# A flamingo decoder block: second attention's layer norm in feature halves, and work moved around its waits

## The edit

- Layer norm of `delta`: it stays on 128 partitions, of which 64 hold the first 128 features of the tokens and 64 the others; the statistics of the halves are joined by copies across the partitions. The normalised `delta` is centred (with a sum taken along in the same instruction) while POOL takes the root, and the centred `x + beta` is made earlier, during the attention's chunks 3 to 6. What PE transposes comes out of one addition, in one transpose instead of two; the statistics of the new `x` are taken after that.
- The bias products of `delta` come behind the last value product, and one `keep_clock` there goes; `KEEP` is 4 instead of 6.
- The exponent and the clip of the last chunk are done in two halves.
- The blocks of the low part of the queries are made on DVE instead of POOL, and the passes of the first score step are in another order.
- Value and key steps of the projections, and copies on ACT, change places; loads of the first expert weights wait for a later score step.

```diff
-VALUES_AT = {3: (2,), 4: (3,), 6: (4,), 7: (5,), 9: (6,), 10: (7,), 11: (8,)}
+VALUES_AT = {3: (2,), 4: (3,), 5: (4,), 6: (5,), 8: (6,), 9: (7,), 10: (8,)}
...
+BESIDE = (3, 4, 5, 6)
+KEEP = 4
...
-                    sp.wait_ge(s1_done, 3 * i - 1)
+                    sp.wait_ge(s1_done, 3 * i + 2)
...
-            pool.wait_ge(q1_split, 1)
-            for o in range(KC):
-                pool.tensor_tensor(qb_lo[:, o], q1_lo[:, o, :].unsqueeze(1).broadcast_to([P, HR, S]),
-                                   eye4[:, :].unsqueeze(2).broadcast_to([P, HR, S]), ALU.mult).then_inc(qbl_ready, 1)
-            inverse_root(3)
-            pool.wait_ge(var_ready, 6)
+            pool.wait_ge(var_ready, 4)
+            pool.tensor_tensor(rstd3[:, :], var3[:, :], mhalf[:, 0:1], ALU.pow).then_inc(rstd_ready, 1)
+            pool.wait_ge(var_ready, 5)
...
+            values1_out(2)
+            keys1_high(1)
             act.preload_act_table(ACT.Exp)
-            keys1_high(1)
-            values1_out(2)
...
-            keys1_high(4)
             for o in range(KC):
                 act.wait_ge(q1_done, o + 1)
                 act.activation(q1_hi[:, o, :], ps[4 + o][:, 0:S], ACT.Identity, bias=bq1[:, o:o + 1]).then_inc(q1_ready, 1)
+            keys1_high(4)
...
-                act.activation(p[:CH, c % PSETS], psum[:CH, b:b + 2, 0:KC * QR], ACT.Exp,
-                               bias=e_bias[:, c:c + 1], scale=e_scale[:, c:c + 1]).then_inc(exp1_done, 1)
+                for r0, r1 in ((0, 2),) if c < NC - 1 else ((0, 1), (1, 2)):
+                    act.activation(p[:CH, c % PSETS, r0:r1], psum[:CH, b + r0:b + r1, 0:KC * QR], ACT.Exp,
+                                   bias=e_bias[:, c:c + 1], scale=e_scale[:, c:c + 1]).then_inc(exp1_done, 1)
...
+            values1(4, 0, 1)
             for m in range(2):
                 pe.wait_ge(zq_ready, m + 1)
                 for j in range(2):
                     mm = pe.transpose(psb[ZT_BANKS[m]][:, j * P:(j + 1) * P], zq[:, (2 * m + j) * P:(2 * m + j + 1) * P], identb[:, :])
                 mm.then_inc(zt_done, 1)
-            values1(4, 0, 1)
+            values1(4, 1, 2)
...
-            values1(4, 1, 2)
             keys1(4)
+            values1(5, 0, 1)
...
-            values1(5)
+            values1(5, 1, 2)
...
+                passes = [(o, m) for o in range(KC) for m in range(3)]
+                if c == 0:
+                    passes = [(0, 0), (0, 1), (1, 0), (1, 1), (0, 2), (1, 2)]
+                for o, m in passes:
+                    k, qq = ((k1_hi, qb_hi), (k1_lo, qb_hi), (k1_hi, qb_lo))[m]
...
-                for j in range(H1 // HR):
+                for j in (0, 2, 1, 3):
                     o, r1 = divmod(j, 2)
+                    if c == NC - 1 and j == 1:
+                        pe.wait_ge(p1_ready, NC + 1)
...
-                if c == NC - 1:
-
-                    pe.wait_ge(k1_lo_ready, 2 * NSB)
-                    pe.wait_ge(bv1_ready, 1)
-                    delta([ones[:1, :TP]], lambda c, cols: bo[:1, cols], True, False)
-                    delta([bv1_cols[:, j, :] for j in range(H1 // HR)], lambda c, cols: wo1[:, c, cols], False, False)
                 values1_product(c)
+            pe.wait_ge(k1_lo_ready, 2 * NSB)
+            pe.wait_ge(bv1_ready, 1)
+            delta([ones[:1, :TP]], lambda c, cols: bo[:1, cols], True, False)
+            delta([bv1_cols[:, j, :] for j in range(H1 // HR)], lambda c, cols: wo1[:, c, cols], False, False)
 
             second = w2[:, 0, :, :].rearrange("p k n -> p (k n)")
-            pe.wait_ge(exp1_done, NC)
+            pe.wait_ge(exp1_done, NC + 1)
             pe.wait_ge(w2_in[0], 32)
-            keep_clock(1, 0, second)
...
-            columns_of_tokens(4)
+            pe.wait_ge(xn_ready, 4)
+            pe.transpose(ps[4][:, 0:P], xs[:, :], ident[:, :]).then_inc(xt_done, 1)
...
-            dve.wait_ge(l1_in, 16)
-
-            ch.link(dve.tensor_scalar(rs[:, :], rs_raw[:, :], 0.0, 0.3, ALU.max, ALU.min))
-            ch.link(dve.tensor_tensor(rs2[:, :], rs[:, :], rs[:, :], ALU.mult))
-            dve.tensor_scalar(gamma[:, :], gamma[:, :], gate[:TP, 1:2], rs[:, 0:1], ALU.mult, ALU.mult)
-            dve.scalar_tensor_tensor(out=x_beta[:, :], in0=beta[:, :], scalar=gate[:TP, 1:2], in1=x[:, :],
-                                     op0=ALU.mult, op1=ALU.add)
-            keys1_low(4)
+            def query_blocks(to, src, o):
+
+                return dve.tensor_tensor(to[:, o], src[:, o, :].unsqueeze(1).broadcast_to([P, HR, S]),
+                                         eye4[:, :].unsqueeze(2).broadcast_to([P, HR, S]), ALU.mult)
+
             for o in range(KC):
                 dve.wait_ge(q1_ready, o + 1)
+                query_blocks(qb_hi, q1_hi.bitcast(F32), o).then_inc(qbh_ready, 1)
                 ins = dve.scalar_tensor_tensor(out=q1_lo[:, o, :], in0=ps[4 + o][:, 0:S], scalar=bq1[:, o:o + 1],
                                                in1=q1_hi[:, o, :].bitcast(F32), op0=ALU.add, op1=ALU.subtract)
-            ins.then_inc(q1_split, 1)
+            ch.link(ins)
             for o in range(KC):
-                dve.tensor_tensor(qb_hi[:, o], q1_hi[:, o, :].bitcast(F32).unsqueeze(1).broadcast_to([P, HR, S]),
-                                  eye4[:, :].unsqueeze(2).broadcast_to([P, HR, S]), ALU.mult).then_inc(qbh_ready, 1)
+                query_blocks(qb_lo, q1_lo, o).then_inc(qbl_ready, 1)
+            keys1_low(4)
+
+            def beside_attention(n):
+
+                if n == 0:
+                    dve.wait_ge(l1_in, 16)
+                    ch.link(dve.tensor_scalar(rs[:, :], rs_raw[:, :], 0.0, 0.3, ALU.max, ALU.min))
+                    dve.tensor_tensor(rs2[:, :], rs[:, :], rs[:, :], ALU.mult)
+                    dve.tensor_scalar(gamma[:, :], gamma[:, :], gate[:, 1:2], rs[:, 0:1], ALU.mult, ALU.mult)
+                elif n == 1:
+                    ch.link(dve.scalar_tensor_tensor(out=x_beta[:, :], in0=beta[:, :], scalar=gate[:TP, 1:2], in1=x[:, :],
+                                                     op0=ALU.mult, op1=ALU.add))
+                elif n == 2:
+                    ch.link(dve.bn_stats(stats[:, :], x_beta[:, :]))
+                    ch.link(dve.bn_aggr(mv[:, :], stats[:, :]))
+                else:
+                    for k in range(2):
+                        dve.tensor_scalar(xc[k * TP:(k + 1) * TP, :], x_beta[:, k * P:(k + 1) * P], mv[:, 0:1], None, ALU.subtract)
 
...
+                if c in BESIDE:
+                    beside_attention(BESIDE.index(c))
+                for r0, r1 in ((0, 2),) if c < NC - 1 else ((0, 1), (1, 2)):
+                    dve.wait_ge(exp1_done, c + r1 if c == NC - 1 else c + 1)
+                    part_p = p[:CH, c % PSETS, r0:r1]
+                    dve.tensor_scalar(part_p, part_p, E_LO, E_HI, ALU.max, ALU.min).then_inc(p1_ready, 1)
...
-            halves = [(d[:TP, k * P:(k + 1) * P], slice(k * TP, (k + 1) * TP)) for k in range(2)]
-            for to, rows in halves:
-                ins = dve.tensor_scalar(to, dc[rows, :], -1e4, None, ALU.mult)
+            ch.link(dve.tensor_scalar(d[:, :], dc[:, :], -1e4, None, ALU.mult))
+            ch.link(dve.copy_predicated(d[:, :], fin[:, :], delta))
+
+            swap = ((slice(0, TP), slice(TP, P)), (slice(TP, P), slice(0, TP)))
+
+            def split_statistics(src):
+
+                ch.link(dve.bn_stats(st2[:, 0:6], src))
+                for to, of in swap:
+                    ins = dve.tensor_copy(st2[to, 6:12], st2[of, 0:6])
+                ch.link(ins)
+                ch.link(dve.bn_aggr(mv2[:, :], st2[:, :]))
+
+            split_statistics(d[:, :])
+            dve.tensor_scalar(var3[:, :], mv2[:, 1:2], rs2[:, 0:1], 1e-5, ALU.mult, ALU.add).then_inc(var_ready, 1)
+
+            ch.link(dve.scalar_tensor_tensor(out=d[:, :], in0=d[:, :], scalar=mv2[:, 0:1], in1=gamma[:, :],
+                                             op0=ALU.subtract, op1=ALU.mult, accum_out=dsum[:, 0:1]))
+            for to, of in swap:
+                ins = dve.tensor_copy(dsum[to, 1:2], dsum[of, 0:1])
             ch.link(ins)
-            for to, rows in halves:
-                ins = dve.copy_predicated(to, fin[rows, :], delta[rows, :])
+            ch.link(dve.tensor_scalar(dmean[:, :], dsum[:, 0:1], dsum[:, 1:2], 1.0 / H, ALU.add, ALU.mult))
+            ch.link(dve.tensor_scalar(dc[:, :], d[:, :], dmean[:, 0:1], None, ALU.subtract))
+            dve.wait_ge(rstd_ready, 4)
+            dve.scalar_tensor_tensor(out=xs[:, :], in0=dc[:, :], scalar=rstd3[:, 0:1], in1=xc[:, :],
+                                     op0=ALU.mult, op1=ALU.add).then_inc(xn_ready, 1)
+            dve.wait_ge(xn_ready, 4)
+            split_statistics(xs[:, :])
+            dve.tensor_scalar(var2[:, :], mv2[:, 1:2], 1e-5, None, ALU.add).then_inc(var_ready, 1)
+            for k in range(2):
```

(52 more changed lines are left out.)

## What the kernel has to compute

```python
def _layernorm(x, axis=-1, eps=1e-05):
    m = jnp.mean(x, axis=axis, keepdims=True)
    v = jnp.var(x, axis=axis, keepdims=True)
    return (x - m) / jnp.sqrt(v + eps)
...
        q = _nan_clean(proj(hs, Wq, bq, S))
        k = _nan_clean(proj(at, Wk, bk, T))
        v = _nan_clean(proj(at, Wv, bv, T))
...
        scores = jnp.clip(scores, -50.0, 50.0)
        probs = jax.nn.softmax(scores, axis=-1)
...
        ctx = jnp.einsum('bhst,bhtd->bhsd', probs, v)
        ctx = ctx.transpose(0, 2, 1, 3).reshape(B, S, H)
        delta = _nan_clean(ctx @ Wo.T + bo)
        rs = jnp.clip(residual_scale, 0.0, RES_SCALE_MAX)
        delta = rs * delta
        mu = delta.mean(axis=-1, keepdims=True)
        var = jnp.mean((delta - mu) ** 2, axis=-1, keepdims=True)
        delta = (delta - mu) / jnp.sqrt(var + EPS_LN) * ln_gamma + ln_beta
...
        logits = flat @ router_w + router_b        # then top 6 of 32 experts, and 2 shared ones
...
    x = x + jnp.tanh(g_xattn[0]) * _L0_xattn_ref(_layernorm(x, axis=-1), ...)
    x = x + jnp.tanh(g_ffn[0]) * _L0_ffn_ref(_layernorm(x, axis=-1), ...)
    x = x + jnp.tanh(g_xattn[1]) * _L1_xattn_ref(_layernorm(x, axis=-1), ...)
    x = x + jnp.tanh(g_ffn[1]) * _L1_ffn_ref(_layernorm(x, axis=-1), ...)
```

## The kernel as it stood

| | before |
|---|---|
| median of 3 runs | 194.51 us (194.36 to 195.66) |
| the profiled execution's own time | 193.15 us |
| its span on the slowest core | 191.0 us |
| spans of the 8 cores | 188.4 to 191.0 us |
| mean granted TensorE clock of the cores | 0.997 to 1.000 |
| busy, PE / DVE / ACT / POOL | 180.1 / 120.0 / 93.0 / 41.4 us |

### Its profile

How to read it: one execution, slowest core, us unless ns; L and a number is a source line. 1 busy time by engine, 2 the same in 40 slices (tenths; PEclk the granted TensorE clock), 3 DMA queues, 4 the chain that set the end, 5 groups by cost and what they waited for, 6 DMA issues and landing times.

```text
span 191.0 us, 3662 instructions; the slowest of 8 cores (188.4 to 191.0 us)
## 1 busy us (share of the span) xinstructions
PE 180.1 (94%) x1471; PEld 133.1 (70%) x1471; DVE 120.0 (63%) x321; ACT 93.0 (49%) x143; POOL 41.4 (22%) x47
## 2 busy tenths in 40 slices
PE   7999979989999999999999997999989989999993
PEld 7588755558877898989989776778867644235661
DVE  0577887499979978858732576776533465784202
ACT  3582647098857677757716237335967200111220
POOL 0017987368810430000500100012000002000000
PEclk9999999999999999999999999999999999999999
DMA  6899999200000692989239993076554075000000
GB/s 150 229 278 335 325 316 189 65 2 5 0 0 0 139 284 73 322 249 322 97 101 266 289 325 97 0 188 136 148 185 117 3 188 217 2 3 0 0 3 12
DMA packets 16652, 27.04 MB, mean 142 GB/s; under 512 B 849, under 2 KB 11979, under 8 KB 16252
## 3 DMA queue, kind: packets, MB, share of 16 engines
q1 hardware_dynamic: 16202, 26.49, 47.7%
q10 hardware_dynamic: 434, 0.32, 0.9%
HBM read 26.75 MB, written 0.06 MB: 140 GB/s over the span
## 4 chain that ended last, share of the span: by engine, by line
PE 70%; DVE 12%; ACT 6%; issue 4%; POOL 4%; DMA 2%; DVEq 0%
PE psum L803 10%; PE psum L700 8%; PE psum L1073 6%; PE psum L1048 6%; PE psum L816 5%; PE psum L980 5%; PE psum L750 4%; PE psum L880 4%; PE psum L764 3%; PE psum L991 3%; PE psum L894 2%; DMA w_raw<-in_w_kv 2%; PE psum L833 2%; PE psum L723 2%; PE psum L1059 2%
## 5 line engine op out<-in xcount | busy, mean ns | idle before, releaser
L803 PE MATMUL psum<-probsT,v 125*128 125x224 f32 x96 | 22.7, 363 | 0.1
L453 POOL TENSOR_TENSOR k_r<-k_var,minus_half 125x4 f32<-125x4 f32 x12 | 14.1, 1175 | 20.8 <-DVE k_var L1170 20.7
L803 PEld LDWEIGHTS psum<-probsT,v 125*128 125x128 f32 x96 | 16.3, 190 | 1.7 <-issue 0.9
L750 PE MATMUL psum<-kT_hi_lo,qT_hi 128*112 128x500 f32 x48 | 17.0, 405 | 0.2 <-DVE s_max L1214 0.2
L700 PE MATMUL psum<-w_hi,ctx_hi 128*125 128x512 f32 x40 | 16.9, 423 | 0.0
L580 ACT COPY probsT<-psum 125x448 f32<-125x448 f32 x17 | 9.0, 532 | 15.6 <-PE psum L816 15.5
L1214 DVE CUSTOM_DVE_ANT_0 probs<-psum,mask 112x500 f32<-112x500 f32 x24 | 15.8, 674 | 1.4 <-issue 1.4
L700 PE MATMUL psum<-w_lo,ctx_hi 128*125 128x512 f32 x40 | 15.8, 395 | 0.0
L700 PE MATMUL psum<-w_hi,ctx_lo 128*125 128x512 f32 x40 | 15.8, 395 | 0.0
L442 POOL TENSOR_TENSOR rstd<-var,minus_half 64x1 f32<-64x1 f32 x4 | 2.4, 599 | 58.2 <-DVE var L1104 58.2
L655 ACT ACTIVATE p<-psum,m_exp_bias,m_exp_scale 125x896 f32<-125x896 f32 x12 | 13.0, 1099 | 4.1 <-PE psum L980 4.1
(11 more groups left out here) (226 smaller groups left out, 398.3 us busy)
## 6 DMA issues: line engine op xcount, KB each, us to landing
e_w<-in_e_w SPq DMA_DIRECT2D x10, 512.0 KB, 6.4
e_w<-in_e_w SPq DMA_DIRECT2D x6, 768.0 KB, 12.4
wq<-in_L_Wq SPq DMA_DIRECT2D x1, 2048.0 KB, 15.0
wo<-in_L_Wo SPq DMA_DIRECT2D x4, 512.0 KB, 8.1
e_b<-in_e_b SPq DMA_DIRECT2D x2, 748.0 KB, 8.6
e_w<-in_e_w SPq DMA_DIRECT2D x2, 640.0 KB, 12.5
ctx_raw<-in_ctxT SPq DMA_DIRECT2D x5, 250.0 KB, 8.5
w_raw<-in_w_kv SPq DMA_DIRECT2D x4, 256.0 KB, 6.5
```

The costliest lines, as they stand in the source:

```text
L453: pool.tensor_tensor(r, kvar[:, c % SLOTS, :], mhalf[:CH, 0:NKV], ALU.pow).then_inc(kr_ready, 1)
L750: mm = pe.matmul(ps[m % 3][:TT, 0:SB], qq[:, 2 * u:2 * u + 2, :].rearrange("p h s -> p (h s)"), kT[:, u // 2, part, n * SB:(n + 1) * SB], ...
L803: mm = pe.matmul(ps[6 + gk % 2][:, 0:QG], V[:CH, c, gk * HD:(gk + 1) * HD], pT[:, r % 2, cc, :], start=c == 0, stop=c == NC - 1)
```

## Timing with the edit

Run time went down by 4.3%.

The changed kernel takes 186.37 us (186.20 to 186.43, 4 runs) where the kernel before takes 194.55 us (194.36 to 195.66): ratio 0.957, 95% interval 0.953 to 0.960. The forecast was 192.3 us. Run once more beside other runs of the kernel before it took 186.37 us again (186.17 to 186.45), ratio 0.964 (0.962 to 0.967): the changed kernel repeats, the one before moves (192.5 to 195.7 us). Executions in which a die got a granted clock of about 0.855 are left out; where too few were left, spans of cores on undisturbed dies are compared instead.

What follows compares the result with a forecast made beforehand. The prediction took a serial PE-DVE chain from last value product to transpose as the bound where the change acts; 1.4 + 1.9 + 0.1 - 0.9 - 0.3 = 2.2 us gained, 194.5 to 192.3 us, range 190.6 to 194.2.

Steps and rivals of the forecast that it cites:

- What bounds the kernel: Last value product to transpose: a serial chain between two long PE stretches; shortening it shifts the PE-bound expert stage behind it.
- Query blocks on DVE alone: 0.9 us lost: Attention's start: two more 0.5 us blocks in a row on DVE, little hidden by first score passes; 0.9 us lost.
- Bias products behind the last value product, last chunk in halves: 1.4 us gained: Attention's end: value product ends sooner, bias products run during the division and end about with it; 1.4 us gained.
- Layer norm: 1.9 us gained, and 0.1 for one transpose: Output product to transpose: statistics and centring off path 1.4, joined halves 0.9, copies cost 0.4; one transpose 0.1 us.
- Gates later: 0.3 us lost: Behind the transpose: router gates come later, since DVE does the statistics and x first; 0.3 us lost.
- The strongest other way, fewer fillers and so a fallen clock: PE idles in the layer norm, clock falls, first expert matmuls' 3.58 us double; about 195.9 us, no separate chance given.

## Looking back

### Why the prediction was wrong

The forecast was 192.3 us (190.6 to 194.2); measured were 186.4. The direction was right, the size off by a factor of almost four. The main cause of the measured outcome: most of the gain came from work put into, or out of the way of, PE's waits ahead of the last scores, not from the layer norm. Put back one at a time, four small moves cost 2.0 us (value steps in the first projections), 1.5 us (spacing of the expert loads), 0.7 us (value copy ahead of the table load) and 0.6 us (query blocks on DVE alone), 4.8 together; the layer norm with all that stands around it, alone, gave 1.9. Each was measured by itself; that they add up is assumed.

- **What bounds the kernel (the step that failed).** The forecast took one stretch as the place where the change acts: last value product to transpose. It gave no term to the value steps of the first projections, to the order on ACT, or to the loads' waits, all three of which were in the diff. The trace before had the price of each: PE waited 1.16 and 1.00 us for keys in two chunks without a value step; it waited 1.07 us for a value copy held up by a table load of 1.28 us; and in the score loop, with no engine to wait for, it stood still 0.68 to 0.90 us on four cores (0, 3, 5 and 7; 0.2 and 0.3 us on two others). These four had the longest spans, 189.8 to 191.0 us against 188.4 to 189.4, and the slowest core sets the time.
- **Query blocks on DVE alone: 0.9 us lost.** Wrong sign. The 0.5 us a block were half of a row of two, and the second of the two had run beside POOL: 0.75 us, against 0.38 for the first. On DVE alone all four take 0.38 to 0.39, and the way from the query product to the first scores became 0.7 us shorter on the median core. Putting the blocks back on both engines, in the old order, cost 0.6 us and gave back 0.4 of the 0.7; what made the other 0.3 was not tried.
- **Bias products behind the last value product, last chunk in halves: 1.4 us gained.** Right mechanism, too large: 0.65 on the median core. The forecast read its rows on the core that ended last, where the last scores and the last value product lay 3.48 us apart; on six of the eight cores it was 3.05 to 3.18. Halves aren't half: two half exponents take 1.35 us where one whole takes 1.10, and a half clip 0.41 where a whole takes 0.63. So the last value product came 0.85 us nearer to the last scores, not more. The bias products do end inside the division, 0.2 us ahead of its end, but then the output product starts 0.25 us after the division where it had been 0.04, and this stretch lost 0.2 us.
- **Layer norm: 1.9 us gained, and 0.1 for one transpose.** Right mechanism, too large: 1.5 in all. That the second statistics and the centring leave the path held. What was mis-sized is the price of the new steps: the forecast took 0.4 us for copies across the halves, but the sums' copies, mean and centring (0.15, 0.16, 0.22 and 0.30 us) hold DVE beyond the root, which is there 0.5 us earlier.
- **Gates later: 0.3 us lost.** Right way and about the size: 0.43, of which PE's wait for the gates shows 0.35.
- **The strongest other way, fewer fillers and so a fallen clock.** It didn't come: the granted clock of the cores is 0.997 to 1.000, though PE idles 0.64 us ahead of the transpose.

What stays open is the remainder. The parts measured by themselves (4.8 and 1.9) make 6.7 us, and beside the later runs of the kernel before (192.96 and 193.2 us) the change gives 6.6 to 6.9. In the first comparison that kernel took 194.5 us; why it was 1.3 to 1.6 us slower there, its runs don't show, and the one execution with a profile, at 193.15 us, isn't one of them. The value steps around the feed-forward's end and the order of the first score passes were not tried by themselves.

### What to carry to other kernels

Price every line of a diff, the one-line reorderings first: a filler moved to where the busiest engine waits was worth more here than a rebuilt layer norm. Take the waits of that engine over the whole span, on a slow core and a fast one, and see which of them a hunk touches. Before a row of several instructions is divided into a price for one, look at the shortest and the longest of them: the difference tells what ran beside.

### What the runs showed of the hardware

- A gap on PE for which the profile names no engine that it waits for can hang on data loads. With the 512 KB expert loads spaced by three more score steps no core showed such a gap; with the old spacing put back PE stopped for 0.8 to 1.2 us on cores 0, 2, 3, 5 and 6 of the profiled execution and not on 1, 4 and 7, and the loop took 16.3 to 18.0 us by core.
- Such a gap can be told by its place and by the instruction packets. It stood ahead of the 86th score matmul on every core that had it, and with the old spacing that matmul never started less than 1.30 us after the end of a 16 KB instruction packet (1.30 to 1.56 us on 24 cores); where the packet had landed 1.9 us or more before, there was no gap.
- A multiplication on DVE that takes 0.38 us alone took 0.75 us beside one on POOL: shared out over both engines in the old order, the four blocks were ready 2.44 us after the copy of the queries on ACT began, on DVE alone in the new order after 2.12.
